# A state-space scan on eight cores: another order for the key products, the skips and the output products

**Trace summary.** One profiled execution on the slowest core, in us unless ns is written; L12 is line 12 of the kernel. 1 busy time (PEld: TensorE's weight loads), 2 busy tenths in 40 slices (PEclk: granted clock), 3 DMA queues, 4 the chain that ended last, 5 costly groups with the idle time before them and its releaser, 6 DMA issues.

```text
span 278.0 us, 5741 instructions; the slowest of 8 cores (273.7 to 278.0 us)
## 1 busy us (share of the span) xinstructions
PE 253.0 (91%) x1851; PEld 175.7 (63%) x1851; DVE 175.5 (63%) x404; ACT 117.2 (42%) x214; POOL 43.4 (16%) x67
## 2 busy tenths in 40 slices
PE   7899988999998769998898999989999898799994
PEld 2434344659646539885567997658866563576773
DVE  4359249699649489478786563897934003788764
ACT  1374765360531150525856557623446562222300
POOL 1220000000001001404400018234000444220000
PEclk9999999999999678999999999999999999999999
DMA  6930000000295000003995520040000222000000
GB/s 153 283 121 1 4 0 0 0 2 1 62 216 177 0 0 4 0 0 107 235 309 154 92 54 2 4 93 5 8 4 8 78 78 75 2 1 0 22 27 31
DMA packets 18985, 16.78 MB, mean 60 GB/s; under 512 B 7022, under 2 KB 16220, under 8 KB 18956
## 3 DMA queue, kind: packets, MB, share of 16 engines
q1 hardware_dynamic: 18668, 16.32, 21.7%
q10 hardware_dynamic: 288, 0.09, 0.3%
HBM read 15.78 MB, written 0.52 MB: 59 GB/s over the span
## 4 chain that ended last, share of the span: by engine, by line
PE 71%; DVE 12%; issue 8%; ACT 3%; DMA 2%; SPq 1%; POOL 1%; DVEq 1%; ACTq 0%; POOLq 0%
PE ps L826 9%; PE ps L2105 6%; PE ps L1349 6%; PE ps L1657 4%; PE ps L852 4%; PE ps L1332 3%; PE ps L952 3%; PE ps L971 3%; PE ps L877 3%; PE ps L974 2%; PE ps L1125 2%; PE ps L1709 2%; PE ps L1667 2%; PE ps L1363 2%; PE ps L928 2%
## 5 line engine op out<-in xcount | busy, mean ns | idle before, releaser
L249 POOL TENSOR_TENSOR var_eps<-mean_var,consts 128x2 f32<-128x2 f32 (+1 forms) x16 | 3.5, 222 | 131.6 <-DVE mean_var L240 131.6
L195 PE MATMUL ps<-zeros 128*128 128x512 bf16 x59 | 17.4, 432 | 1.9 <-POOL zeros L429 1.7
L572 DVE SCALAR_TENSOR_TENSOR acc<-xpad,mamba_cols,acc 128x512 f32<-128x512 f32 x24 | 16.7, 744 | 2.7 <-ACT acc L460 2.7
L1349 PE MATMUL ps<-inner,f_all 128*128 128x128 f32 x128 | 16.1, 280 | 1.0 <-DVE inner L1291 1.0
L1349 PEld LDWEIGHTS ps<-inner,f_all 128*128 128x128 f32 x128 | 14.8, 192 | 1.5 <-issue 1.1
L826 PE MATMUL ps<-y,w_in 128*128 128x512 f32 x32 | 14.5, 597 | 0.4 <-ACT y L306 0.4
L852 PE MATMUL ps<-w_out,y 128*128 128x256 f32 x64 | 14.8, 379 | 0.0
L1040 ACT COPY selT<-ps 128x512 f32<-128x512 f32 x12 | 11.5, 1081 | 7.5 <-PE ps L1125 7.5
L826 PE MATMUL ps<-xnT,w_in 128*128 128x512 f32 x32 | 14.3, 599 | 0.4 <-ACT xnT L287 0.4
L563 DVE COPY xtok<-ps 128x512 f32<-128x512 f32 x8 | 5.3, 685 | 12.7 <-PE ps L866 12.7
L219 DVE BATCH_NORM_STATS2 stats<-X 128x6 f32<-128x256 f32 x24 | 9.0, 415 | 6.2 <-DMA X<-in_L_attn_x 5.4
(11 more groups left out here) (223 smaller groups left out, 595.4 us busy)
## 6 DMA issues: line engine op xcount, KB each, us to landing
f_all<-in_L_ffn_f SPq DMA_DIRECT2D x16, 512.0 KB, 11.9
ew<-in_L_ffn_expert_w SPq DMA_DIRECT2D x8, 256.0 KB, 3.1
w_in<-in_L_attn_W_in SPq DMA_DIRECT2D x2, 512.0 KB, 7.4
consts<-in_consts SPq DMA_DIRECT2D x1, 941.0 KB, 12.6
X<-in_L_attn_x SPq DMA_DIRECT2D x2, 256.0 KB, 4.7
X<-in_L_attn_x SPq DMA_DIRECT2D x1, 512.0 KB, 10.5
w_out<-in_L_attn_W_out SPq DMA_DIRECT2D x1, 512.0 KB, 13.1
out<-x_own SPq DMA_DIRECT2D x4, 128.0 KB, 1.7
```

Of the source, the lines that this page charges most:

```text
L195: pe.matmul(kept["ps"][:, bank, :], kept["zeros"][:, 0:P], kept["zeros"][:, :], start=True, stop=True)
L572: ins = dve.scalar_tensor_tensor(acc[:, m, :], xpad[:, m, k - 1:k - 1 + TW], conv_w[:, m, k - 1:k], acc[:, m, :], ALU.mult, ALU.add)
L1349: t = pe.matmul(ps[:, unit_bank(unit), o:o + P], f2[:, u, pair % QUAD, k * P:(k + 1) * P], inner[:, pair % INNER_SLOTS, :], start=True, st ...
```

**Old kernel.**

| | before |
|---|---|
| time, median of 3 runs | 280.01 us (278.5 to 295.41) |
| the profiled execution | 279.61 us |
| its span, slowest core (7) | 278.0 us (cores: 273.7 to 278.0) |
| PE busy | 253.0 us, 91% |
| DVE busy | 175.5 us, 63% |
| ACT busy | 117.2 us, 42% |
| POOL busy | 43.4 us, 16% |
| chain that ended last | PE 71%, DVE 12%, issue 8%, ACT 3% |
| mean granted TensorE clock, core 7 | 0.980 |

**Task.**

```python
xz = x @ W_in;  x_ssm, z = jnp.split(xz, 2, axis=-1)         # 1024 tokens, 256 -> 2 x 512
xc = _silu(causal_conv(x_ssm, conv_w, taps=4) + conv_b)
x_dbl = xc @ W_x                                             # 1 + 16 + 16 columns
delta = jax.nn.softplus(x_dbl[..., :1])
B_mat, C_mat = x_dbl[..., 1:17], x_dbl[..., 17:]
A_bar = jnp.exp(delta * -jnp.exp(A_log));  B_bar = delta * B_mat
h[t] = A_bar[t] * h[t-1] + B_bar[t] * xc[t];  y[t] = h[t] . C_mat[t]
out = ((y + xc * D_param) * _silu(z)) @ W_out
```

**Modification.** The large key products are made ahead of the small ones, and the projection of the fourth part of the next tile behind both. ScalarE copies the last two turned inputs instead of VectorE, and reads the token columns (`tok`) ahead of the exponential of `a1`. The products with the skips and the output products of the third and fourth chunk of the tile before are placed elsewhere in TensorE's list, and four `keep_awake` matmuls of zeros are dropped. VectorE's list has the first norm's statistics, the residual, the convolution of the next tile, the states and the placing of delta at other places.

```diff
--- before.py
+++ after.py
@@ -460,6 +460,13 @@
                     act.activation(acc[:, m, :], ps[:, m % 2, :], ACT.Identity, scale=conv_w[:, m, TAPS - 1:],
                                    bias=conv_b[:, m:m + 1]).then_inc(S["tap"].sem, 1)
 
+            def x_copies(i, cs):
+
+                act.wait_ge(*S["y"].at(i, 0))
+                for c in cs:
+                    act.wait_ge(*S["xtp"].at(i, c + 1))
+                    act.copy(xtok[:, c, :], ps[:, 6 + c % 2, :]).then_inc(S["xt"].sem, 1)
+
             def copy_z(j, par, ms):
 
                 for m in ms:
@@ -516,19 +523,21 @@
                 act.activation(soft[:, :], soft[:, :], ACT.Ln, bias=1.0).then_inc(S["soft"].sem, 1)
                 if front:
                     first_taps(i + 1, (0, 1))
+                x_copies(i, (2, 3))
+                if front:
                     copy_x(i + 1, (2,))
                     first_taps(i + 1, (2,))
 
                 act.wait_ge(*S["a2"].at(i))
                 act.activation(a2[:, :], a2[:, :], ACT.Exp, scale=a_col[:, :]).then_inc(S["e2"].sem, 1)
-                act.wait_ge(*S["a1"].at(i))
-                act.activation(a1[:, :], a1[:, :], ACT.Exp, scale=a_neg[:, :]).then_inc(S["e1"].sem, 1)
 
                 act.wait_ge(*S["tokp"].at(i))
                 act.wait_ge(*S["w2"].at(i, 0))
                 act.wait_ge(*S["cm"].at(i, 0))
                 act.wait_ge(*S["g2"].at(i, 0))
                 act.copy(tok[:, TILE * XD:], ps[:, xd_bank[i], TILE * XD:TOKC]).then_inc(S["tok"].sem, 1)
+                act.wait_ge(*S["a1"].at(i))
+                act.activation(a1[:, :], a1[:, :], ACT.Exp, scale=a_neg[:, :]).then_inc(S["e1"].sem, 1)
                 if front:
                     copy_x(i + 1, (3,))
                     first_taps(i + 1, (3,))
@@ -641,11 +650,11 @@
                 dve.wait_ge(*S["bd"].at(i))
                 dve.wait_ge(*S["off"].at(i, 0))
                 dve.tensor_tensor(f2[:, :], a2[:, :], bd[:, :], ALU.mult).then_inc(S["f2"].sem, 1)
+                place_delta(i)
                 dve.wait_ge(*S["e1"].at(i))
                 dve.wait_ge(*S["rep"].at(i, 3))
                 dve.wait_ge(*S["y"].at(i, 0))
                 dve.tensor_tensor(f1p[:, :], a1[:, :], ps[:, rep_banks[i][2], :], ALU.mult).then_inc(S["f1p"].sem, 1)
-                place_delta(i)
                 dve.wait_ge(*S["f1p"].at(i))
                 dve.tensor_tensor(chunks(f1), chunks(f1p),
                                               const("block_of_state").unsqueeze(1).to_broadcast([P, TILE, P]), ALU.mult).then_inc(S["f1"].sem, 1)
@@ -776,35 +785,31 @@
                         skip(i - 1, 1 - half, (c,))
                     convolve(i, some)
                 history(i, half)
-                x_copies(i, (0,))
-                place_keys(i)
+                x_copies(i, (0, 1))
                 if before:
                     residual(i - 1, (0,))
+                place_keys(i)
+                running_delta(i)
+                if before:
                     dve.wait_ge(*S["res"].at(i - 1, 1))
                     pick.nrm.vector_part_stats(dve, 0, 0)
-                x_copies(i, (1,))
-                running_delta(i)
-                x_copies(i, (2, 3))
                 factors(i)
                 chunk_decays(i)
                 block_exponents(i)
-                if front:
-                    convolve(i + 1, CONV[:2])
-                if before:
-                    residual(i - 1, (1,))
                 keys_times_inputs(i)
                 matrix(i)
-                states(i, half, (0,))
+                if front:
+                    convolve(i + 1, CONV[:4])
+                    states(i, half, range(TILE))
                 if before:
+                    states(i, half, (0,))
+                    residual(i - 1, (1,))
                     dve.wait_ge(*S["res"].at(i - 1))
                     pick.nrm.vector_part_stats(dve, 0, 1)
+                    states(i, half, (1,))
                     pick.nrm.vector_part_apply(dve, 0, 0)
-                states(i, half, (1,))
-                if before:
+                    states(i, half, (2,))
                     pick.nrm.vector_part_apply(dve, 0, 1)
-                states(i, half, (2, 3) if front else (2,))
-                if front:
-                    convolve(i + 1, CONV[2:4])
 
             steps(dve, first, step, end)
 
@@ -861,7 +866,7 @@
             def turn_x(i, half, c):
 
                 if c >= 2:
-                    pe.wait_ge(*S["xt"].at(i, c - 1))
+                    pe.wait_ge(*S["xt"].at(i, 2))
                 for m in range(KI):
                     t = pe.transpose(ps[:, 6 + c % 2, m * P:(m + 1) * P], xcT[:, half, m, c * P:(c + 1) * P], const("ident"))
                 t.then_inc(S["xtp"].sem, 1)
@@ -878,6 +883,7 @@
                 t.then_inc(S["xdT"].sem, 1)
                 pe.wait_ge(*S["ys"].at(i, 0))
                 turn_x(i, half, 0)
+                turn_x(i, half, 1)
                 pe.wait_ge(*S["xd"].at(i))
                 if before:
                     pe.wait_ge(*S["zc"].at(i))
@@ -891,15 +897,11 @@
                     t = pe.transpose(ps[:, xd_bank[i], c * XD:(c + 1) * XD], xd[0:XD, c * P:(c + 1) * P], const("ident", XD)[:, 0:XD])
                 t.then_inc(S["tokp"].sem, 1)
                 repeat(1, "sel_b")
-                if front:
-                    repeat(2, "sel_c")
-                turn_x(i, half, 1)
-                if before:
-                    end(i - 1, 1 - half, (2,))
+                repeat(2, "sel_c")
                 turn_x(i, half, 2)
                 turn_x(i, half, 3)
                 if before:
-                    end(i - 1, 1 - half, (3,))
+                    end(i - 1, 1 - half, (2,))
                 if front:
                     project(i + 1, 1 - half, (2,))
 
@@ -913,21 +915,21 @@
                         t = pe.matmul(ps[:, xd_bank[i], o:o + 32], src[:, c * P:(c + 1) * P], const("ident")[:, 0:32],
                                       start=True, stop=True)
                 t.then_inc(S["tokp"].sem, 1)
+
+
+                pe.wait_ge(*S["cm"].at(i, 1))
+                pe.wait_ge(*S["xt"].at(i))
+                for c in range(TILE):
+                    pe.matmul(ps[:, 6 + c // 2, (c % 2) * Q * NS:(c % 2 + 1) * Q * NS], const("same_block"),
+                              cm[:, c, 0:Q * NS], start=True, stop=True)
+                pe.wait_ge(*S["tok"].at(i))
+                pe.wait_ge(*S["cm"].at(i))
+                for c in range(TILE):
+                    t = pe.matmul(ps[:, xd_bank[i], TOKC + c * Q:TOKC + (c + 1) * Q], const("same_block"),
+                                  cm[:, c, Q * NS:], start=True, stop=True)
+                t.then_inc(S["crep"].sem, 1)
                 if front:
                     project(i + 1, 1 - half, (3,))
-                if before:
-                    repeat(2, "sel_c")
-
-
-                pe.wait_ge(*S["cm"].at(i))
-                for c in range(TILE):
-                    pe.matmul(ps[:, xd_bank[i], TOKC + c * Q:TOKC + (c + 1) * Q], const("same_block"),
-                              cm[:, c, Q * NS:], start=True, stop=True)
-                pe.wait_ge(*S["xt"].at(i))
-                for c in range(TILE):
-                    t = pe.matmul(ps[:, 6 + c // 2, (c % 2) * Q * NS:(c % 2 + 1) * Q * NS], const("same_block"),
-                                  cm[:, c, 0:Q * NS], start=True, stop=True)
-                t.then_inc(S["crep"].sem, 1)
 
 
                 pe.wait_ge(*S["f1"].at(i))
@@ -935,31 +937,33 @@
                     t = pe.matmul(ps[:, scan_bank[i], c * P:(c + 1) * P], f2[:, c * P:(c + 1) * P],
                                   f1[:, c * P:(c + 1) * P], start=True, stop=True)
                 t.then_inc(S["off"].sem, 1)
+
+                def skip(c):
+                    for m in range(KI):
+                        pe.matmul(ps[:, 4 + c, m * P:(m + 1) * P], skips[:, m, :], xcT[:, half, m, c * P:(c + 1) * P],
+                                  start=(m == 0), stop=False, skip_group_check=True)
+
                 if front:
                     project(i + 1, 1 - half, (4, 5, 6, 7))
                 if before:
-                    keep_awake(pe, kept, rep_banks[i][1], 4)
-
-
-                pe.wait_ge(*S["xt"].at(i))
+                    skip(1)
+                    end(i - 1, 1 - half, (3,))
+                    pe.wait_ge(*S["a3"].at(i))
+                    skip(0)
+                    pe.wait_ge(*S["g1"].at(i))
+                    skip(2)
+                    skip(3)
+
+
                 pe.wait_ge(*S["w2"].at(i))
                 pe.wait_ge(*S["mt0"].at(i))
                 for c in range(TILE):
                     t = pe.matmul(ps[32 * c:32 * c + NS, scan_bank[i], :], w2[:, c, :], xtok[:, c, :], start=True, stop=True)
                 t.then_inc(S["hc"].sem, 1)
-                def skip(c):
-                    for m in range(KI):
```

(19 more changed lines are left out.)

**Effect.** The edit saved 3.5% of the run time.

The changed kernel takes 269.83 us (median of 4 runs, 269.51 to 270.09), the kernel before beside it 279.96 us: a ratio of 0.965, with a 95% interval of 0.962 to 0.969. That is 10.1 us less. Medians here are over all executions of a kernel; the ratios leave out those in which the cores of one die ran at a lower granted clock and took several per cent longer.

What follows compares the result with a forecast made beforehand. The scan was taken to be bound by a chain passing between TensorE and VectorE. The terms 2.0 + 3.0 + 2.4 + 2.3 = 9.7 us off 280.0 gave 270.5 us, range 267 to 275.5 us.

Steps and rivals of the forecast that it cites:

- The key order and the copies: Second tile: VectorE loses two input copies, running delta starts earlier, large products fill the wait ahead of small ones; 2.0 us.
- The clock: Second tile: with the wait filled the granted clock holds; of 5.1 us lost, about 3.0 us lies on the path.
- Skips and output products in the wait for M: Second tile: skips and third and fourth output products run while VectorE makes M; about 2.4 us saved.
- The first tile: First tile: large products move into the wait, replacing a projection; vector work starts earlier, TensorE's waits shrink; about 2.3 us.
- The normalization and the extra repeat product: The change's cost, a vector normalization and a repeat product brought forward, was claimed to stay off the path.
- The way to slower that was named: First tile's wait drops the clock, second tile's drop stays, ScalarE copies delay exponentials; about 283 us, chance of slower 0.02.

**Why the prediction was right, and where its terms were not.**

The kernel got 10.1 us faster (279.96 to 269.83 us), and the forecast was 9.7 us less, at 270.5 us. The main cause is that the vector work and the matmuls of the scan's second tile no longer wait for one another in turn: from that tile's first product with W_x to its first product with M 24.9 us pass instead of 34.4 us on the core that was slowest before. It has two parts. With nothing but matmuls of zeros put into TensorE's waits of the kernel before, the stretch took 30.3 us: 4.1 us were the clock, which had fallen to half (1.2 GHz) for parts of it. The other 5.4 us are the order of the work.

- *The key order and the copies, forecast at 2.0 us, the idle time that they remove.* Too small. Undone alone, where the clock held, the key order costs 1.4 us and the two copies on VectorE 1.2 us. What was sized at nothing beyond that is the rest of VectorE's list, although the term names an earlier running delta: the residual and the first statistics stand elsewhere, and the running delta begins 3.88 us after the first copy of the inputs instead of 6.20 us. The three single parts (1.4, 1.2 and 1.1 for the skips) make 3.7 of the 5.4 us. The other 1.7 us are left by subtraction, and no run undid VectorE's list, or the second turned input that TensorE now makes earlier, alone. Read along the two lists at full clock, the 5.4 us are 2.3 ahead of the running delta, 1.9 at the key products, 0.6 by the residual that stood ahead of M and 0.6 by the skips.
- *The clock, forecast at 3.0 us.* The mechanism was right and the size short: 4.1 us in the stretch on the core with the long fall, and 3.5 us in the time of the kernel before with its waits filled (278.12 against 281.60 us). Of the 4.1 us, 2.5 are a longer wait of VectorE for the key products (4.55 against 2.05 us) and 1.6 are skip products at half clock.
- *Skips and output products in the wait for M, forecast at 2.4 us.* Too large: with the skips back behind the state products and the output products back ahead of the running sums, the stretch took 1.1 us more where the clock held. The 2.4 us are what the skips outlasted M by (106.54 to 108.91 us) in a stretch that ran below full clock, where they took 4.81 us; at full clock they take 3.84 us and outlast M by 0.8 us. The other 1.6 us are the clock's, so the step counted a part of the clock's price a second time. The two steps together, 5.4 us forecast, came to 4.1 + 1.1 = 5.2 us.
- *The first tile, forecast at 2.3 us.* It gave 2.2 us, but only by half of the reason given. With the small products first and the projection ahead of them, as it was, the off-diagonal products of that tile started after 17.28 us against 17.27 us: moving the large products buys nothing there, as TensorE is full in either order. The other half holds: the vector work comes earlier, and TensorE's waits ahead of the off-diagonal products shrink from 2.2 to 0.4 us. That needs the copies off VectorE: with them back these products came 1.6 us later where the clock held, and 3.0 us later on a core where it fell.
- *The normalization and the extra repeat product, forecast to stay off the path.* The first norm's statistics did not: they take VectorE 1.3 us right ahead of the factors of the second tile, in the place of the copies, while the exponential that the factors need is ready 1.2 us before they end. They cost nothing in the balance only because they had stood on the same chain before, ahead of the running delta.
- *That all of it stays to the end.* It did not. The product of the logits now stands behind the last product with M, so TensorE waits 1.05 us for VectorE's comparison before it can turn them (1.35 us in that stretch), and on two cores the clock is at 0.68 and 0.69 between 245 and 250 us, which makes the last stretch of one 1.55 us longer than the slowest core's was before, and that of the other, now the slowest, 1.7 us. The fall itself is not new: one core had it before (0.83 from 250 to 260 us), with a last stretch just as long (35.0 us). But then the long fall in the scan picked the slowest core, and now that all cores leave the scan alike, the late one does. Neither was in the sum.

So the total is near partly by luck, because errors of either sign met: 7.4 us forecast for the second tile against 9.5 us measured, less 2.9 us given back. In the two profiles another 1.6 us belong to the start and to a wait in the feed-forward layer, which the change did not touch. The way to slower that was named, a fall of the clock in the first tile for want of its projection, did not happen in the profile of the changed kernel (1.00 on all cores there). It can happen, though: with the copies back on VectorE the clock falls to half there on six of eight cores, and the kernel takes 282.71 us beside 281.60 us for the one before, on a chip where the changed kernel itself was not run.

The Trainium skill's page "TensorE: Matmul & The Clock Gate", section "What's actually happening", says that the gate goes by how busy the engine has been of late; the trace agrees, with 1.00 in every window of the second tile once the waits are filled, be it by useful work or by zeros.

**What to carry to other kernels.**

Where a granted clock below 1.00 stands behind a chain of short waits, count the waits and the half-speed work together, and price work that you mean to move by a row at full clock (here 3.84 us, not 4.81 us); otherwise the clock is counted twice. Look at such a mean in windows of 1 us, too: the 0.81 of the kernel before between 100 and 109 us was 0.50 for some 4 us and 1.00 for the rest. To learn what the clock alone costs, fill the waits with matmuls of zeros and change nothing else. And undo parts one at a time: here the parts hold each other up, since the large products go first without a wait only if the engine that frees their bank is not the one that everything waits for (with the copies back on VectorE they waited 1.43 us).

**What the runs showed of the hardware.**

- The clock fell to half (0.50, or 1.2 GHz) behind several short waits. In the kernel before, TensorE waited 0.97, 0.28 and 1.81 us between 84 and 93 us, and the clock was 0.50 from 93 to 98 us on core 7; with the small products first again, behind waits of 0.44 and 2.26 us, it was 0.50 from 89.5 to 95 us on core 0; with the copies back on VectorE, behind waits of 0.37 and 1.43 us, it was 0.50 from 48 to 51 us on core 7, while cores 0 and 6 kept 1.00 behind the same waits. The Trainium skill's page "TensorE: Matmul & The Clock Gate", section "A second HAM failure mode: psum-queue depth-cycling", tells of a kernel in which short, frequent idle times between groups of matmuls make the clock swing between its two levels.
- Cores that run the same program differ in it. In one execution of the kernel before, the same window from 93 to 98 us had 0.50 on five cores, 0.66 on core 0, 0.69 on core 5 and 1.00 on core 1, and 3.6 us of the 4.3 us between the spans of core 7 (278.0 us) and core 5 (273.7 us) lie in the stretch with that window. Since the slowest core is the time, a fall that may come has to be priced as one that comes.
- A chip can add a fall of its own, of another kind. On the one that ran the kernel before with its waits filled and the three kernels with one part undone, the clock went to 0.81 and not to 0.50, on all eight cores somewhere between 18 and 39 us, and it did so while TensorE was busy: with the skips back, core 2 had 0.81 from 60 to 75 us with TensorE busy for all of these 15 us, and core 0 had 1.00 in the same 15 us with as much work. In the traces of the other runs the clock never stays at 0.81: every fall in them reaches 0.50. The kernel before took 281.60 us on that chip where the two other groups of runs had it at 279.96 us and at 278.48 to 279.02 us.
